# Row maxima 26 pairs ahead instead of 28, their turn two steps later, and a rearranged tail in an attention stage

## The chip, the cores and the metric

The kernel runs on one core of one Trainium2 chip. The metric is the device time of one execution in microseconds (us), as the median of several runs. Five engines matter: PE (matmuls), DVE (vector), ACT (scalar activations), POOL (GpSimd) and SP (which here only issues DMAs). Each works through its own instructions in order; semaphores hold them together.

## What is computed

The reference takes x of shape 2 x 2048 x 128 and applies three residual parts: half a feed-forward layer, an attention, and half the same feed-forward layer again.

```python
x = x + 0.5 * ffn(layernorm(x))     # 8 experts of 176, top 2, and a shared expert
x = x + attention(layernorm(x))     # 16 heads of 8, q and k normed and partly rotated
x = x + 0.5 * ffn(layernorm(x))

scores = einsum('bqhd,bkhd->bhqk', q, k)
attn = softmax(scores)              # over all 2048 keys
out = einsum('bqhk,bkhd->bqhd', attn, v) @ wo.T
```

## The kernel before

The stages are blocks, one behind the other, with a barrier of all engines between two of them: loads, norm, routing, first experts, q/k/v, attention, second experts. The change lies in the attention.

The two batches of 16 heads are 32 heads, each in two halves of 1024 queries: 64 units. A unit has 16 **steps**, one for each 128 keys, so there are 1024 steps. Step t does the following.

- PE makes two score tiles of 128 keys x 512 queries (line 1222, with the maxima's three bfloat16 parts as extra rows of q, so that the scores come out less their row's maximum).
- ACT exponentiates the two tiles (1156).
- PE weighs the values with the result of two steps earlier (1234). It writes the sums of a head into one bank, which ACT copies to `sums` at the second step of the next head (`keep_sums`, 1161), and SP stores in four DMAs (`store_group`, 1074). The first weighing of a head waits for that copy.

The maxima are found ahead of the steps. A **pair** r is two matmuls of 128 queries x 512 keys (1198) and one reduction on DVE over the 1024 columns (1269); 16 pairs make the maxima of one unit. Step t issues pair t + LEAD between its scores, two banks (`MRING`) of pairs can be under way, and the first LEAD pairs are issued ahead of the first step. When a unit's pairs are through, DVE takes the last maximum (1277), POOL splits it into three bfloat16 parts (1088 to 1094), PE turns the parts into rows (`turn_maxima`, 1212) at step TURN of the unit before the one that needs them, through the ring of three banks that the scores use too; ACT copies the rows out (1168), and SP writes them into q_head with a DMA of 6 KB (`place_maxima`, 1119). The first scores of a unit wait for that DMA.

```python
LEAD = PAIRS_OF_UNIT + 12        # 28
TURN = 9
TAIL_FROM = STEPS - LEAD + 1     # 997: the first step of the tail's own count
```

The **tail** is the work of class `Late` for the first batch, set beside the last steps, in which no pairs are left: PE projects the four blocks of attention output (1405, at 0 to 3 of the tail's count), DVE adds them to x and normalizes (1412 to 1467), PE turns each block (1476, `TAIL_TURNS`), ACT and DVE split it into a high and a low part (1481, 1486), PE makes the router's scores (1492, `TAIL_SCORES`) and turns them back two steps later (1506), ACT copies scores and logits (1500, 1513), DVE routes in a chain of small operations (1543 to 1577), PE turns the result (1583, `TAIL_COMB`), DVE copies it and SP stores it to `comb_rows` (1597).

At the very end the sums of the last head go out in four DMAs, two issued by ACT and two by POOL, and the barrier (recorded under line 1059) follows. The second experts' stage begins with SP's loads of `comb_rows` into `e_cw` (730), 256 KB for the first, which POOL's products (684) wait for, and, between them, with the load of the last heads' sums (1367, 1373).

Of the kernel before, what the change touches and what calls it, by code (L numbers as in the profile page):

```python
# [38 lines left out]
BH = BATCH * HEADS  # L39
# [7 lines left out]
PRIME = 1  # L47
# [27 lines left out]
def prime(eng, *sems):  # L75


    for s in sems:
        eng.sem_inc(s, PRIME)
# [904 lines left out]
def load_head(sp, q, k, q_rows, k_rows, loaded):  # L984

    for base in (HALF, 0):
        for part in range(3):
            first = PAIRS.index((part, 0))
            times = 3 - part
            rows = slice(base + first * HD, base + (first + times) * HD)  # L990
            same = q_rows[:, part, :].unsqueeze(0).broadcast_to([times, HD, SEQ])
            sp.dma_start(q[rows, :], same).then_inc(loaded, 16)
            sp.dma_start(k[rows, :], k_rows[:, 0:times, :].rearrange("d j t -> j d t")).then_inc(loaded, 16)
# [13 lines left out]
def attention_phase(nc, sem, kept, ps, v, identb, q, k, vals, q_rows, k_rows, qk_loaded, qk_stored,  # L1007
# [12 lines left out]
    PAIRS_OF_UNIT = 2 * TILES  # L1020
    STEPS = UNITS * KT
    ENTRIES = KT * CHUNKS + 1
    LEAD = PAIRS_OF_UNIT + 12
    TURN = 9
    WEIGH_AFTER = 2
    SRING = 3
    MRING = 2
# [1 line left out]
    HALF_BLK = BLK // 2  # L1029
    TAIL_FROM = STEPS - LEAD + 1  # L1030

    assert ENTRIES % SRING == 0 and (STEPS // KT) * PAIRS_OF_UNIT == STEPS and STEPS % MRING == 0
    assert PAIRS_OF_UNIT < LEAD < 2 * PAIRS_OF_UNIT
    max_scored = sem("at_max_scored")
# [9 lines left out]
    sums_kept = sem("at_sums_kept")  # L1044

    def turned_at(u):

        return 0 if u == 0 else 1 + (u - 1) * ENTRIES + CHUNKS * (TURN + 1)

    def entry(t, c):  # L1050

        u, g = divmod(t, KT)
        return 1 + u * ENTRIES + g * CHUNKS + c + (1 if g > TURN and u < UNITS - 1 else 0)

    def head_done(h):

        return (h + 1) * 2 * KT + PRIME

    with ExitStack() as tmp:
# [12 lines left out]
        def store_group(queue, h, j, stored=sums_stored):  # L1072
            halves = sum_rows[h].rearrange("d (a j t) -> j d a t", a=2, j=4)
            queue.dma_start(halves[j], sums[32 * j:32 * j + HD1, :].rearrange("d (a t) -> d a t", a=2)).then_inc(stored, 16)
# [39 lines left out]
        @block.sync  # L1114
        def _(sp):
            def place_maxima(u):
                h, half = divmod(u, 2)
                sp.wait_ge(exped, turned_at(u) + 1)
                sp.dma_start(q[h % BUFS][MROW:MROW + MR, half * SEQ // 2:(half + 1) * SEQ // 2], mrows[:]).then_inc(max_placed, 16)

            def store_sums(h):
                sp.wait_ge(sums_kept, h + 1 + PRIME)
                for j in range(4):
                    store_group(sp, h, j)

            def load(h):
                i = h % BUFS
                load_head(sp, q[i], k[i], q_rows[h], k_rows[h], qk_loaded[i])

            prime(sp, sums_stored)  # L1130
            for h in range(1, BUFS):
                load(h)
            for i in range(len(qk_stored)):
                sp.wait_ge(qk_stored[i], 16 * 2 * len(range(i, NB, len(qk_stored))))
            place_maxima(0)
            for h in range(BH):
                if h >= 1:
                    store_sums(h - 1)
                place_maxima(2 * h + 1)
                if h >= 1 and h - 1 + BUFS < BH:  # L1140
                    sp.wait_ge(weighed, head_done(h - 1))
                    load(h - 1 + BUFS)
                if h < BH - 1:
                    place_maxima(2 * h + 2)
                late.attention_sp(sp, h)
            late.store_comb(sp, 0)

        @block.scalar
        def _(act):
            def exps(t):  # L1150
                if t >= PROBS:
                    act.wait_ge(weighed, t - PROBS + 1 + PRIME)
                for c in range(CHUNKS):
                    n = entry(t, c)
                    act.wait_ge(scored, n + 1)
                    act.activation(prob[:, t % PROBS, c, :], ps[:, S + n % SRING, :], ACT.Exp).then_inc(exped, 1)  # L1156

            def keep_sums(h):
                act.wait_ge(weighed, head_done(h))
                act.wait_ge(sums_stored, 16 * SUM_DMAS * h + PRIME)  # L1160
                act.activation(sums[:], ps[:, O, :], ACT.Copy).then_inc(sums_kept, 1)  # L1161

            def keep_maxima(u):
                n = turned_at(u)
                act.wait_ge(scored, n + 1)
                if u:
                    act.wait_ge(max_placed, 16 * u)
                act.activation(mrows[:], ps[0:MR * TILES, S + n % SRING, 0:P], ACT.Copy).then_inc(exped, 1)

            prime(act, sums_kept)  # L1170
            keep_maxima(0)
            for t in range(STEPS):
                u, g = divmod(t, KT)
                exps(t)
                if g == TURN and u < UNITS - 1:
                    keep_maxima(u + 1)
                late.tail_act(act, t - TAIL_FROM, M)
                if t >= 2 * KT and t % (2 * KT) == WEIGH_AFTER - 1:
                    keep_sums(t // (2 * KT) - 1)
            keep_sums(BH - 1)  # L1180
            act.wait_ge(sums_kept, BH + PRIME)
            for j in (0, 1):
                store_group(act, BH - 1, j)
            for t in range(STEPS, TAIL_FROM + late.TAIL):
                late.tail_act(act, t - TAIL_FROM, M)

        @block.tensor
        def _(pe):
# [19 lines left out]
            def turn_maxima(u):  # L1208
                n = turned_at(u)
                free(n)  # L1210
                pe.wait_ge(max_split, (u + 1) * VSTEPS)
                pe.matmul(ps[0:MR * TILES, S + n % SRING, 0:P], mparts[u % BUFS][:].rearrange("p a t -> p (a t)"), identb[:],
                          start=True, stop=True).then_inc(scored, 1)

            def scores(t, c):
                u, g = divmod(t, KT)
                h, half = divmod(u, 2)
                n, at = entry(t, c), (2 * half + c) * BLK
                if g == 0 and c == 0:
                    pe.wait_ge(max_placed, 16 * (u + 1))  # L1220
                free(n)
                pe.matmul(ps[:, S + n % SRING, :], k[h % BUFS][0:KS, g * P:(g + 1) * P],  # L1222
                          q[h % BUFS][0:KS, at:at + BLK], start=True, stop=True).then_inc(scored, 1)
# [15 lines left out]
            prime(pe, weighed)  # L1239
            for r in range(LEAD):  # L1240
                for one in range(2):
# [3 lines left out]
            for t in range(STEPS + WEIGH_AFTER):  # L1245
                u, g = divmod(t, KT)
                for c in range(CHUNKS):
                    if t < STEPS:
                        scores(t, c)
                    if t + LEAD < STEPS:  # L1250
                        maxima(t + LEAD, c)
                if t >= WEIGH_AFTER:
                    weigh(t - WEIGH_AFTER)
                if g == TURN and u < UNITS - 1:
                    turn_maxima(u + 1)
# [33 lines left out]
class Late:  # L1289
# [335 lines left out]
            self.divide(pool, u - 52)  # L1625

    PROJECTS = (0, 1, 2, 3)
    TAIL_TURNS = (9, 10, 11, 12)
    TAIL_SCORES = (13, 14, 15, 16)
    TAIL_COMB = 28  # L1630
    TAIL = TAIL_COMB + 1

    def tail_pe(self, pe, at, M, max_reduced, steps):
        for blk in range(BPS):
            if at == self.PROJECTS[blk]:
                pe.wait_ge(max_reduced, steps - 1 if blk < 2 else steps)
                self.project(pe, blk, M + blk, BPS)
            if at == self.TAIL_TURNS[blk]:
                self.turn(pe, blk, M + blk, BPS)
            if at == self.TAIL_SCORES[blk]:  # L1640
                self.score(pe, blk, M + blk)
            if at == self.TAIL_SCORES[blk] + 2:
                self.turn_back(pe, blk, M + blk)
        if at == self.TAIL_COMB:
            self.turn_comb(pe, 0, M)

    def tail_act(self, act, at, M):
        for blk in range(BPS):
            if at == self.TAIL_TURNS[blk] + 1:
                self.keep_high(act, blk, M + blk)  # L1650
            if at == self.TAIL_SCORES[blk] + 1:
                self.keep_scores(act, blk, M + blk)
            if at == self.TAIL_SCORES[blk] + 3:
                self.keep_logits(act, blk, M + blk)
        if at == self.TAIL_SCORES[-1] + 3:
            self.exps_shared(act, 0)
        if at == self.TAIL_SCORES[-1] + 4:
            self.exps(act, 0)
# [271 lines left out]
```

## Time and profile before

| | |
|---|---|
| runs of the kernel, median of 3 | 1861.07 us (1859.72 to 1861.16) |
| the profiled execution | 1850.1 us, span of its instructions 1848.3 us |
| busy: PE, DVE, ACT, POOL | 94%, 87%, 80%, 21% of the span |
| attention | 379 to 1604 us, of which its tail from 1558 us |
| mean granted TensorE clock | 0.977 of full speed |

The profile is of one execution, taken by the hardware profiler. Times in it are microseconds from the span's first instruction. Matmuls on PE overlap, two of them in different rows of the array above all, so a PE that is busy isn't at its peak. A row of a timeline gives start, length, engine, line, operation, what is written and read, how many instructions were merged, and in brackets the idle time of the engine ahead of it and what ended it.

### The profile page before, as it was taken

The numbers are of one execution on the slowest core, as the hardware profiler recorded it, in microseconds if no ns is written. First come the engines' busy times: TensorE is split into PE (matmuls) and PEld (weight loads), VectorE is DVE, ScalarE is ACT, GpSimd is POOL, SyncE is SP. The second block draws the span as 40 slices with busy tenths as digits, with TensorE's granted clock in tenths as the row PEclk, the third lists the DMA queues.
The fourth block names the chain that finished last, engine by engine and source line by source line (L and its number), as shares of the span: only waits on it lengthen the run. The fifth ranks groups of instructions, "written<-read, shape, count | busy, mean of one in ns | idle before, by whom it ended". The sixth has DMA issues, their size and how long they took to land. (4 is left out here: it accounts for less than half of the span.)

```text
span 1848.3 us, 38632 instructions
## 1 busy us (share of the span) xinstructions
PE 1735.1 (94%) x14911; PEld 738.0 (40%) x14911; DVE 1604.6 (87%) x1965; ACT 1473.2 (80%) x2757; POOL 383.8 (21%) x561
## 2 busy tenths in 40 slices
PE   5699997879999999999999999999999999999998
PEld 3488776612222222222222222222222223377886
DVE  7566775689999999999999999999999999377665
ACT  3455564719999999999999999999999998756565
POOL 4366552310000000000000000000010000175665
PEclk9899998959999999999999999999999999999999
DMA  4464340220100010001000111010101110174542
GB/s 109 90 131 127 103 114 4 93 96 4 32 26 21 22 33 25 21 22 35 23 22 23 34 33 36 22 35 25 45 24 34 33 31 20 35 142 112 131 133 77
DMA packets 66612, 100.72 MB, mean 54 GB/s; under 512 B 12357, under 2 KB 34374, under 8 KB 65916
## 3 DMA queue, kind: packets, MB, share of 16 engines
q1 hardware_dynamic: 62150, 96.08, 19.6%
q10 hardware_dynamic: 4214, 2.13, 0.5%
q8 instruction: 117, 1.92, 0.4%
q14 instruction: 67, 0.55, 0.1%
q0 software_dynamic: 64, 0.04, 0.0%
HBM read 86.52 MB, written 11.30 MB: 53 GB/s over the span
## 5 line engine op out<-in xcount | busy, mean ns | idle before, releaser
L1269 DVE TENSOR_REDUCE at_mx<-ps 128x1 f32<-128x1024 f32 x1024 | 1169.4, 1215 | 12.7 <-PE ps L1198 12.3
L1156 ACT ACTIVATE at_prob<-ps 128x512 f32<-128x512 f32 x2048 | 1111.2, 596 | 66.4 <-PE ps L1222 45.7
L1234 PE MATMUL ps<-at_prob,vals 128*32 128x256 f32 x8192 | 655.0, 391 | 15.2 <-ACT at_sums L1161 15.2
L1198 PE MATMUL ps<-k_head,q_head 48*128 48x512 bf16 x2048 | 641.2, 389 | 14.3 <-PEq L795 7.8
L1222 PE MATMUL ps<-q_head,k_head 51*128 51x512 bf16 x2048 | 630.3, 382 | 5.0
L1234 PEld LDWEIGHTS ps<-at_prob,vals 128*32 128x32 f32 x8192 | 162.2, 108 | 428.5 <-ACT at_prob L1156 403.6
L684 POOL TENSOR_TENSOR e_part<-e_silu,e_cw 128x512 f32<-128x512 f32 (+1 forms) x208 | 268.0, 1290 | 205.6 <-ACT e_silu L655 98.4
L1222 PEld LDWEIGHTS ps<-q_head,k_head 51*128 51x128 bf16 x2048 | 130.1, 93 | 434.5 <-ACT at_prob L1156 404.4
L697 DVE TENSOR_TENSOR ps<-e_part,ps 128x512 f32<-128x512 f32 (+1 forms) x208 | 144.5, 695 | 146.6 <-POOL e_part L684 144.1
L1088 POOL TENSOR_TENSOR at_mparts<-at_neg,at_zero 128x8 bf16<-128x8 f32 x64 | 12.8, 200 | 1104.0 <-DVE at_neg L1277 1104.0
L655 ACT ACTIVATE e_silu<-ps 128x512 f32<-128x512 f32 (+1 forms) x208 | 124.2, 597 | 122.3 <-PE ps L611 119.8
L1198 PEld LDWEIGHTS ps<-k_head,q_head 48*128 48x128 bf16 x2048 | 127.2, 93 | 41.5 <-DVE at_mx L1269 32.3
L662 ACT ACTIVATE q_head<-ps 128x512 fp32r<-128x512 f32 (+1 forms) x156 | 93.2, 597 | 41.3 <-DVE ps L697 31.0
L703 DVE TENSOR_TENSOR q_head<-ps,q_head 128x512 fp32r<-128x512 f32 (+1 forms) x156 | 106.7, 684 | 3.4 <-ACT q_head L662 3.0
L611 PE MATMUL ps<-xnT_hi,wgate_hi 128*128 128x512 f32 x208 | 87.2, 419 | 14.9 <-ACT e_silu L655 9.6
L629 PE MATMUL ps<-q_head,wdown_hi 128*128 128x512 f32 (+1 forms) x312 | 98.1, 395 | 2.5 <-DVE q_head L703 2.4
L611 PE MATMUL ps<-xnT_lo,wgate_hi 128*128 128x512 f32 x208 | 82.1, 395 | 0.0
L611 PE MATMUL ps<-xnT_hi,wgate_lo 128*128 128x512 f32 x208 | 81.9, 394 | 0.0
L619 PE MATMUL ps<-xnT_hi,wup_hi 128*128 128x512 f32 x192 | 75.7, 394 | 0.0
L619 PE MATMUL ps<-xnT_lo,wup_hi 128*128 128x512 f32 x192 | 75.6, 394 | 0.0
L619 PE MATMUL ps<-xnT_hi,wup_lo 128*128 128x512 f32 x192 | 75.5, 393 | 0.0
L629 PEld LDWEIGHTS ps<-q_head,wdown_hi 128*128 128x128 f32 (+1 forms) x312 | 57.1, 187 | 20.1 <-issue 5.0
(256 smaller groups left out, 1197.8 us busy)
## 6 DMA issues: line engine op xcount, KB each, us to landing
e_cw<-comb_rows SPq DMA_DIRECT2D x80, 256.0 KB, 3.4
e_cw<-comb_rows SPq DMA_DIRECT2D x32, 224.0 KB, 3.3
e_cw<-comb_rows SPq DMA_DIRECT2D x32, 192.0 KB, 3.3
q_head<-q_rows SPq DMA_DIRECT2D x64, 96.0 KB
k_head<-k_rows SPq DMA_DIRECT2D x64, 96.0 KB
e_cw<-comb_rows SPq DMA_DIRECT2D x32, 160.0 KB, 3.0
e_cw<-comb_rows SPq DMA_DIRECT2D x48, 96.0 KB, 2.5
e_cw<-comb_rows SPq DMA_DIRECT2D x32, 128.0 KB, 3.2
```

Source lines behind the costliest of these rows:

```text
L611: last = pe.matmul(ps[:, gate_bank(n), :], wgate[wp][:, cols], xnT[xp][:, tokens], start=(m == 0), stop=(m == len(PASSES) - 1))
L619: last = pe.matmul(ps[:, UP + n % UPS, :], wup[wp][:, cols], xnT[xp][:, tokens], start=(m == 0), stop=(m == len(PASSES) - 1))
L629: last = pe.matmul(ps[:, Y, :], wdown[wp][0:rows[c], c, :], hidden[hp][n % HIDDENS][0:rows[c], :], start=(c == 0 and m == 0), stop=(c == C ...
L655: act.activation(silu[0:r, n % 2, :], ps[0:r, gate_bank(n), :], ACT.Silu).then_inc(silued, 1)
L684: pool.tensor_tensor(part[0:r, n % 2, :], silu[0:r, n % 2, :], cw[0:r, n % CW, :], ALU.mult).then_inc(weighted, 1)
L697: dve.tensor_tensor(ps[0:rows[c], UP + n % UPS, :], part[0:rows[c], n % 2, :], up, ALU.mult).then_inc(product, 1)
L703: dve.tensor_tensor(hidden[LO][n % HIDDENS][0:r, :], ps[0:r, UP + n % UPS, :], hidden[HI][n % HIDDENS][0:r, :].bitcast(F32), ALU.subtract) ...
L1156: act.activation(prob[:, t % PROBS, c, :], ps[:, S + n % SRING, :], ACT.Exp).then_inc(exped, 1)
L1198: made = pe.matmul(ps[:, M + 2 * (r % MRING) + one, :], q[h % BUFS][HALF:HALF + KR, tile * P:(tile + 1) * P], k[h % BUFS][HALF:HALF + KR, ...
L1222: pe.matmul(ps[:, S + n % SRING, :], k[h % BUFS][0:KS, g * P:(g + 1) * P], q[h % BUFS][0:KS, at:at + BLK], start=True, stop=True).then_inc ...
L1234: done_one = pe.matmul(ps[32 * j:32 * j + 32, O, half * HALF_BLK:(half + 1) * HALF_BLK], vals[h % BUFS][:, g, :], prob[:, t % PROBS, j // ...
L1269: dve.tensor_reduce(mx[u % BUFS][:, j // 2, j % 2:j % 2 + 1], ps[:, at:at + 2, :].rearrange("p a t -> p (a t)"), AX.X, ALU.max).then_inc(m ...
```

## The change

LEAD goes from 28 to 26 and TURN from 9 to 11, so that TAIL_FROM goes from 997 to 999. The tail's turns go from 9 to 12 of its count to 8 to 11, its scores from 13 to 16 to 11 to 14, its last turn from 28 to 26. Of the last head's four stores, one of ACT's two is issued by SP, behind the store of the routing's result.

```diff
@@ attention_phase
-    LEAD = PAIRS_OF_UNIT + 12
-    TURN = 9
+    LEAD = PAIRS_OF_UNIT + 10
+    TURN = 11
@@ sync
             late.store_comb(sp, 0)
+            sp.wait_ge(sums_kept, BH + PRIME)
+            store_group(sp, BH - 1, 1)
@@ scalar
             act.wait_ge(sums_kept, BH + PRIME)
-            for j in (0, 1):
-                store_group(act, BH - 1, j)
+            store_group(act, BH - 1, 0)
@@ class Late
-    TAIL_TURNS = (9, 10, 11, 12)
-    TAIL_SCORES = (13, 14, 15, 16)
-    TAIL_COMB = 28
+    TAIL_TURNS = (8, 9, 10, 11)
+    TAIL_SCORES = (11, 12, 13, 14)
+    TAIL_COMB = 26
     TAIL = TAIL_COMB + 1
```

## Rows read from the trace of the kernel before

**Rows 1.** The page's costliest groups: busy us, mean ns, idle ahead of it and releaser.

```profile
L1269 DVE TENSOR_REDUCE at_mx<-ps 128x1 f32<-128x1024 f32 x1024 | 1169.4, 1215 | 12.7 <-PE ps L1198 12.3
```

**Rows 2.** Windows: length; PE, PEld, DVE, ACT, POOL busy; granted clock; DMA share, GB/s.

```profile
380.00:400.00 20.00, 17.23 (x35) 2.12 (x34) 20.00 (x18) 0.00 (x0) 0.00 (x0) 0.50 0.20 74
...
600.00:1000.00 400.00, 393.35 (x4214) 103.14 (x4218) 397.80 (x371) 383.90 (x731) 20.13 (x99) 1.00 0.08 26
...
1558.00:1604.00 46.00, 45.50 (x391) 17.61 (x387) 23.39 (x81) 36.49 (x75) 4.20 (x6) 1.00 0.01 3
```

**Rows 3.** DVE's timeline over one head.

```profile
1026.61 14.79 DVE L1269 TENSOR_REDUCE at_mx<-ps 128x1 f32<-128x1024 f32 x13
1041.58 3.53 DVE L1269 TENSOR_REDUCE at_mx<-ps 128x1 f32<-128x1024 f32 x3 [0.19 <-PE ps L1198]
...
1045.11 18.19 DVE L1269 TENSOR_REDUCE at_mx<-ps 128x1 f32<-128x1024 f32 x16
1063.21 0.16 DVE L1277 TENSOR_REDUCE at_neg<-at_mx 128x8 f32<-128x16 f32 x1
```

**Rows 4.** PE's timeline, the same head, from its step 24 on.

```profile
1027.77 0.39 PE L1222 MATMUL ps<-q_head,k_head 51*128 51x512 bf16 x1
1027.88 0.39 PE L1198 MATMUL ps<-k_head,q_head 48*128 48x512 bf16 x1
...
1029.99 0.22 PE L1212 MATMUL ps<-identb,at_mparts 128*24 128x128 bf16 x1
...
1032.60 0.39 PE L1222 MATMUL ps<-q_head,k_head 51*128 51x512 bf16 x1
...
1037.03 0.39 PE L1222 MATMUL ps<-q_head,k_head 51*128 51x512 bf16 x1
...
1039.24 0.39 PE L1222 MATMUL ps<-q_head,k_head 51*128 51x512 bf16 x1
...
1040.34 0.64 PE L1234 MATMUL ps<-at_prob,vals 128*32 128x256 f32 x8 [0.49 <-ACT at_sums L1161]
```

**Rows 5.** DVE's timeline at the start of the attention.

```profile
379.85 21.17 DVE L1269 TENSOR_REDUCE at_mx<-ps 128x1 f32<-128x1024 f32 x18 [5.15 <-PE ps L1198]
...
417.12 1.22 DVE L1269 TENSOR_REDUCE at_mx<-ps 128x1 f32<-128x1024 f32 x1 [0.78 <-PE ps L1198]
418.80 2.36 DVE L1269 TENSOR_REDUCE at_mx<-ps 128x1 f32<-128x1024 f32 x2 [0.46 <-PE ps L1198]
```

**Rows 6.** SP's timeline behind the turn at 1029.99.

```profile
1030.71 0.78 SPq L1119 DMA_DIRECT2D q_head<-at_mrows  x1
```

**Rows 7.** Line 1074, the sums' stores: ns min/median/max of an issue, and landing.

```profile
L1074 SPq DMA_DIRECT2D sum_rows<-at_sums x124: 746/800/1007, 453.0 to 1559.9; - x124
...
DMA to landing us min/median/max: 1.9/2.0/2.1
```

**Rows 8.** The chain that ended last, first piece of the next stage.

```profile
1607.32 4.22 DMA e_cw<-comb_rows
```

**Rows 9.** PE's timeline in the tail.

```profile
1575.96 0.66 PE L1476 MATMUL ps<-ident,at_xn 128*128 128x128 f32 x4
```

**Rows 10.** DVE's timeline in the tail.

```profile
1571.59 2.14 DVE L1467 TENSOR_SCALAR at_xn<-x,at_small 128x128 f32<-128x128 f32 x8
...
1578.64 0.69 DVE L1486 TENSOR_TENSOR xnT_lo<-ps,xnT_hi 128x512 fp32r<-128x512 f32 x1 [0.80 <-ACT xnT_hi L1481]
...
1594.87 0.29 DVE L1543 TENSOR_REDUCE at_top<-logits 128x16 f32<-128x128 f32 x1 [10.47 <-ACT logits L1513]
```

**Rows 11.** The DMA queues' timelines around the end of the attention.

```profile
1603.96 2.51 ACTq L1074 DMA_DIRECT2D sum_rows<-at_sums  x2
...
1604.10 1.38 SPq L1597 DMA_DIRECT2D comb_rows<-at_combT  x2
...
1604.24 1.34 POOL L1074 DMA_DIRECT2D sum_rows<-at_sums  x2 [30.73 <-ACT at_sums L1161]
...
1608.71 0.60 SPq L1367 DMA_DIRECT2D at_den<-sum_rows  x1
```

## The prediction

> **What bounds the kernel now.** I read the page first, then the windows by stage, then the timelines of one head of the attention, of its start and of its tail. On the page VectorE's costliest group is one line, the maxima's reduction L1269: 1169 us busy with 12.7 us of idle time ahead of it, nearly all of it behind the maxima's matmuls on PE [rows 1]. The windows say which stage that is: from 600 to 1000 us DVE is busy 397.8 of 400 us, ACT 383.9; in the tail (1558 to 1604) PE is busy 45.5 of 46 us and DVE only half [rows 2]. So 1024 reductions in a row set the pace of the attention, and after the last of them the steps that are left run at PE's pace.
>
> What counts now is the pace itself. In one half-head 16 reductions take from 1045.11 to 1063.21, which is 18.10 us or 1.131 each. The other half has a hole: 13 reductions that begin at 1026.61 should let the next begin at 1026.61 + 13 x 1.131 = 1041.31, but it begins at 1041.58, so 0.27 us are lost once per head [rows 3]. PE's timeline says why. Steps 28 to 34 of a head, counted from its first, run from 1032.60 to 1039.24, 6 steps of 1.107: here PE doesn't wait for DVE, it is behind and catches up, by 1.131 - 1.107 = 0.024 us a step. Two things put it behind: the maxima's turn on PE (L1212, step 25 of the head, at 1029.99, with the copy on ACT that the ring waits for), and the first weighing of a new head, which waits 0.49 us for ACT to copy the old head's sums (step 34, at 1040.34). Before the turn PE is level with DVE: at 1027.77 it has scored, and the maxima that come with it start 0.11 later [rows 4]. So the hole in DVE is what the sums' wait leaves over after PE's reserve is used up.
>
> **The change, part by part.**
>
> *26 pairs ahead instead of 28.* Step t goes with maxima t + 28 now and with t + 26 then, so every step comes two reductions sooner, while the reductions themselves stay where they are. At the end 26 steps are left to run without maxima instead of 28. That takes away 2 x 1.131 = 2.26 us. At the start two of the reductions move from the stretch ahead of the steps, where 18 took from 379.85 to 401.02 or 1.176 each [rows 5], to the paced one: 2 x (1.176 - 1.131) = 0.09 us less. No instruction is added or removed.
>
> *The turn at step 11 instead of 9.* TURN + LEAD stays 37, so the turn sits behind the same maxima as before and neither DVE's small reduction nor GpSimd's four splits are asked for sooner. What moves is its place in the head: steps 11 and 27 instead of 9 and 25. From the turn at 27 to the wait for the sums at 34 PE has two steps fewer to catch up, so its reserve is 2 x 0.024 = 0.048 us smaller, and the hole in DVE goes from 0.27 to about 0.32. Heads 1 to 31 have it: 31 x 0.048 = 1.49 us more. If PE had the reserve back already at step 32, this term would be 0; if all the delay that the turn puts on PE were left, the hole could be larger by what PE regains in the seven steps, 7 x 0.024 = 0.17, or 5.2 us in all. I take 1.49, because the 1.107 steps go on right up to the wait.
>
> The copied row must also be back in q_head before the next unit's first scores: turn at 1029.99, issue on SP at 1030.71 [rows 6], first scores at 1037.03. Now that is 7.04 us; with two steps less 7.04 - 2 x 1.107 = 4.83. SP issues 0.72 us after the turn, so the DMA may take 4.11 us. Its landing stands in no row. The nearest are the sums' stores, 18 KB, with 1.9 to 2.1 us [rows 7], and at the far end a first load of the next stage, 256 KB, with 4.22 [rows 8]. The row is 6 KB on an idle queue, so I take 2.0: 2.1 us to spare, cost nothing. SP has nothing else queued at steps 11 and 27 that could not wait: the next head's loads are issued behind it, as before, and come two steps later in the head but at the same maxima, so the pairs that need them see no difference.
>
> *Tail turns and scores.* The tail's own count starts two steps later (step 999 for 997). Turns at 8 to 11 of it are steps 1007 to 1010 (1006 to 1009 before), scores at 11 to 14 are steps 1010 to 1013 as before, and the comb's turn is step 1025 as before. So PE has the same work in nearly the same order, two plain steps shorter, and DVE's chain starts at the same point of it. Block 0's turn now comes at 1575.96 [rows 9] and would come one step sooner, near 1574.86. The eight normalizations run 1571.59 to 1573.73, so block 0's four are done at about 1572.7: 2.2 us of cover. The low part of block 0 is done at 1579.33, 3.4 us behind its turn; its scores would come three steps behind the turn, some 5.1 us: covered by 1.7. DVE then waits 10.47 us for the logits [rows 10], so the routing starts as much sooner as PE does. If one of these covers were gone PE would stand still, and the 2.26 would shrink by what is missing.
>
> *Last sums on three queues.* ACT issues two stores now, 1603.96 to 1606.47; SP's two comb stores end at 1605.48 and GpSimd's two at 1605.58. The next stage starts at 1607.32 [rows 8, 11], behind a barrier that all engines must reach. With one store less ACT is done near 1605.2. SP gets a third, behind the comb: at 0.80 us, the median of the sums' stores on its queue [rows 7], it ends near 1606.3. So by the rows the last arrival is at most 0.19 us sooner; from below the gain is nothing, if GpSimd's end is the real last one. I take 0.10. The load of these sums is issued at 1608.71, a store issued by 1605.5 with 2 us to landing is there by 1607.6, so the load doesn't wait. The Trainium skill (DMA: Bandwidth & Descriptors, Issuing engines are not separate DMA queues) says that spreading DMAs over engines saves only the sequencer's time to issue them, and (SWDGE vs HWDGE vs iDMA) that GpSimd's are written by software. By that, GpSimd would still be writing when its issue is booked as over and the gain would be 0, with a sum of 0.86 us less. No row here shows when GpSimd is really done.
>
> **The sum.** -2.26 - 0.09 + 1.49 - 0.10 = -0.96 us. The profiled execution took 1850.1 us (span 1848.3), 11 us less than the median of the runs, 1861.07. All terms are waits and issue times of one stage, so I carry them over as they are: 1861.07 - 0.96 = 1860.1.
>
> **The rivals.**
>
> *The hole doesn't grow.* If PE's small delay is absorbed elsewhere, only -2.26 - 0.09 - 0.10 = -2.45 is left: 1858.6. For it: ACT has 4% of idle time in the paced stretch. Against it: the unbroken 1.107 steps. Chance 0.20.
>
> *The clock.* From 380 to 400 us the granted clock is 0.50, the lower of the two levels (1.2 GHz); the first weighing steps fall in that stretch and cost DVE idle times of 0.78 and 0.46 us [rows 2, 5]. If the rise keeps its place in time while the steps start two sooner, two more steps run at 1.2 GHz for about 1.24 us: -0.96 + 1.24 = +0.28, 1861.3. If it comes with the steps, nothing changes. The Trainium skill (TensorE: Matmul & The Clock Gate, What's actually happening) has the throttled state as the default, released by activity; by that the rise would come with the steps, and no row here shows what it follows. Chance of the later rise, or of a like loss in the tail: 0.16.
>
> *The row lands late* (the other side). If the row of maxima takes the 4.22 us of [rows 8] and not 2.0, each of 63 units stands still for 4.22 - 4.11 = 0.11 us: +6.9 - 0.96 = +5.9, 1867.0. It decides from a landing of 4.11 us on. Against it: 6 KB, a free queue, 1.9 to 2.1 for larger stores. Chance 0.05, and 0.03 for the hole at its upper bound (+5.2 - 2.45 = +2.8, 1863.8) or more.
>
> *The barrier was ACT's alone.* If ACT's second store was all that held it and SP's third costs nothing, 1606.47 - 1605.2 = 1.27 is gained; with the first rival -2.35 - 1.27 = -3.6, 1857.5. Chance 0.06.
>
> *The tail gives it back.* A wait in the tail takes the two steps: -0.09 + 1.49 - 0.10 = +1.3, 1862.4. The covers of 1.7 and 2.2 us speak against it. Chance 0.06.
>
> **How the numbers follow.** My forecast has 0.44, for 1860.1, about what -0.96 comes to within a few tenths. 0.2% is 3.7 us, about what a measurement of this kernel can tell from no change; all cases but the late row, and the ACT case with luck, lie inside it. So same 0.82; faster 0.10 (the ACT case, and something in the next stage's first loads that I can't price); slower 0.08 (the late row; the upper bound of the hole, 2.8 us, is over the mark only with another loss beside it). For the range I leave out the late row and the far end of the ACT case: 1857.2 to 1862.8, which holds the clock's case and the tail's.
>
> **What would show it.** Right: reductions from 379.9 on still at 1.131, DVE's idle before L1269 grown from 12.7 to about 14 us, each head's hole at 0.24 instead of 0.19 of shown idle; first scores two pairs earlier; about 2.2 us less between the last reduction and the barrier; no wait of L1222 for a DMA. Wrong: a wait of the first scores of a unit, PE idle before the tail's transposes or scores, a barrier that comes more than 0.3 us sooner behind the sums' copy, or a changed first 30 us of the next stage, where loads and not PE set the pace.

## The result, and the profile after

The changed kernel takes 1854.66 us, the median of 20 executions (1851.87 to 1856.87), against 1859.38 for the kernel before (20 executions, 1854.35 to 1862.67). The ratio is 0.9977, 95% interval 0.9969 to 0.9984: 0.23% faster, a little over the forecast's 0.2% mark, and the time is below its range. A second set (c2) gave 0.9986 (0.9971 to 1.0), and e1, which differs from after in the last stores alone, 0.9993 (0.9979 to 1.0007).

The profiled execution took 1855.92 us (span 1854.1). That is more than the 1850.1 of the profiled execution of before, so the spans can't be compared. The attention can. First the page of after, the group that answers to [rows 1], and the window from 600 to 1000 us, which answers to that of [rows 2]:

```profile
L1270 DVE TENSOR_REDUCE at_mx<-ps 128x1 f32<-128x1024 f32 x1024 | 1167.8, 1216 | 13.3 <-PE ps L1199 13.1
```

```profile
600.00:1000.00 400.00, 392.93 (x4213) 102.89 (x4209) 397.28 (x372) 384.24 (x731) 20.11 (x99) 1.00 0.08 26
```

The idle time ahead of the reductions grew by 0.6 us, their busy time fell by 1.6. (The 31 holes, one for each head behind the first, have 7.6 us of idle time where they had 6.2, as forecast; the wait ahead of the first reduction is 0.6 shorter.) The reductions set the pace as before. VectorE's timeline over one head of after answers to [rows 3]:

```profile
851.39 12.53 DVE L1270 TENSOR_REDUCE at_mx<-ps 128x1 f32<-128x1024 f32 x11
864.15 5.75 DVE L1270 TENSOR_REDUCE at_mx<-ps 128x1 f32<-128x1024 f32 x5 [0.24 <-PE ps L1199]
869.82 0.16 DVE L1278 TENSOR_REDUCE at_neg<-at_mx 128x8 f32<-128x16 f32 x1
869.90 18.19 DVE L1270 TENSOR_REDUCE at_mx<-ps 128x1 f32<-128x1024 f32 x16
```

The hole now comes after 11 reductions, not 13, and shows 0.24 us of idle time instead of 0.19, both as forecast. But look at what stands behind it. In [rows 3] the three reductions behind the hole take from 1041.58 to 1045.11, 3.53 us; three at 1.131 with the small reduction's 0.076 would be 3.47. Here five take 5.75, against 5.73 so worked out. TensorE's timeline, against [rows 4], shows the turn at step 27 and the same wait for the sums:

```profile
1148.29 0.22 PE L1213 MATMUL ps<-identb,at_mparts 128*24 128x128 bf16 x1
...
1156.51 0.64 PE L1235 MATMUL ps<-at_prob,vals 128*32 128x256 f32 x8 [0.49 <-ACT at_sums L1163]
```

The attention can be cut at instructions that all the kernels have. In the table "start" runs from the first reduction to reduction 33, "paced" from there to the end of the last one, "tail" from there to the start of the last copy of the sums on ACT, and "barrier" from this start to the first matmul of the next stage (L611). Reductions are counted from 0. Times are us, from one profiled execution of each kernel.

| kernel | LEAD (pairs ahead), TURN | start | paced | tail | barrier |
|---|---|---|---|---|---|
| before | 28, 9 | 40.10 | 1140.01 | 43.38 | 4.01 |
| after | 26, 11 | 39.93 | 1139.82 | 40.98 | 4.00 |
| after, second profile (c2) | 26, 11 | 40.99 | 1139.77 | 40.98 | 4.00 |
| e5 | 28, 11 | 40.10 | 1140.93 | 43.38 | 4.01 |
| e3 | 26, 9 | 42.64 | 1139.04 | 40.71 | 4.01 |
| e4 | 26, 11, old tail | 39.94 | 1139.62 | 41.13 | 5.57 |
| e8 | 24, 12 | 40.87 | 1137.86 | 38.86 | 4.01 |

From before to after the stage is 2.75 us shorter (0.15%): 0.17 at the start, 0.19 in the paced stretch, 2.40 in the tail. The forecast had +1.49 in the paced stretch. Of its 0.19 nothing stands in the usual head, which takes 36.69 us in both; the one head with VectorE's reciprocal (L1379 of before) goes from 38.53 to 38.28.

### The profile page after: what moved, and what is told of

Read it like the earlier page. It is cut to its first block and busy times, and to the rows that moved or that the text cites. A ratio compares the mean times of both kernels' runs of the same rounds, so it can differ in the third digit from the quotient of the medians.

```text
span 1854.1 us, 38632 instructions
## 1 busy us (share of the span) xinstructions
PE 1748.6 (94%) x14911; PEld 750.5 (40%) x14911; DVE 1602.9 (86%) x1965; ACT 1473.6 (79%) x2757; POOL 383.8 (21%) x561
## 3 DMA queue, kind: packets, MB, share of 16 engines
q10 hardware_dynamic: 4187, 2.12, 0.4%
## 5 line engine op out<-in xcount | busy, mean ns | idle before, releaser
L611 PE MATMUL ps<-xnT_hi,wgate_hi 128*128 128x512 f32 x208 | 87.5, 421 | 15.2 <-ACT e_silu L655 9.8
L611 PE MATMUL ps<-xnT_lo,wgate_hi 128*128 128x512 f32 x208 | 82.3, 395 | 0.0
L611 PE MATMUL ps<-xnT_hi,wgate_lo 128*128 128x512 f32 x208 | 81.9, 394 | 0.0
```

The costliest lines, as they stand in the source:

```text
L611: last = pe.matmul(ps[:, gate_bank(n), :], wgate[wp][:, cols], xnT[xp][:, tokens], start=(m == 0), stop=(m == len(PASSES) - 1))
```

## The experiments

Medians are of the executions given in brackets; the ratio is to the kernel before, run on the same chip in turn. Three kernels are the given ones again: c1 and c1b are the kernel before, c2 the changed one.

### The edits taken apart: e1, e2, e4

e1 is the changed kernel with its old last stores; e2 is the kernel before with the new ones (the same edit the other way round).

```diff
-            sp.wait_ge(sums_kept, BH + PRIME)
-            store_group(sp, BH - 1, 1)
-            store_group(act, BH - 1, 0)
+            for j in (0, 1):
+                store_group(act, BH - 1, j)
```

> LEAD, TURN and the tail's counts as in the changed kernel, the last sums issued as before (two by ACT). Theory A (the gain is two reductions less ahead of the steps, the stores give nothing): first reduction to last sums copy 1220.7 us as in the changed kernel, 4.0 us from the copy to the next stage, time that of the changed kernel within noise, 2.5 to 3 us under the kernel before. Rival B (the stores on three queues carry what the two profiles don't show, some 1.5 us): 1.5 us slower than the changed kernel.

> The kernel before with only the last sums on three queues. Theory A: the same as before within 0.3 us in the profile, 4.0 us from the last sums copy to the next stage. Rival B: 1.5 us faster than before.

e1: 1855.41 us (12), ratio 0.9993 (0.9979 to 1.0007), barrier 4.02. e2: 1854.93 (12), 0.9990 (0.9974 to 1.0006), barrier 4.01. With the table's 4.00 and 4.01 that makes four profiles, two with each form of the stores, within 0.02 us. By the profiles the store edit is worth nothing; the times of e1 and e2, one with each LEAD, can't be told apart.

e4 is the changed kernel with the old numbers of the tail.

```diff
-    TAIL_TURNS = (8, 9, 10, 11)
-    TAIL_SCORES = (11, 12, 13, 14)
-    TAIL_COMB = 26
+    TAIL_TURNS = (9, 10, 11, 12)
+    TAIL_SCORES = (13, 14, 15, 16)
+    TAIL_COMB = 28
```

> LEAD 26 and TURN 11 with the tail's old counts (turns 9 to 12, scores 13 to 16, comb 28), so that scores and comb come two steps later than in the changed kernel. Theory A: first reduction to last sums copy unchanged at about 1220.7, but the routing's result is ready two steps (2.2 us) later, so the time from the sums copy to the next stage grows from 4.0 by 1.3 to 2.2 us: most of the gain of the two pairs is given back. If the tail's counts don't matter: 4.0 us as in the changed kernel, same time.

1855.37 us (12), ratio 0.9991 (0.9976 to 1.0005). The tail takes 41.13, which is 2.25 under before: the two intervals alone. The barrier takes 1.57 longer. The timeline of e4, all engines and queues, says why:

```profile
1608.89 0.60 ACT L1163 ACTIVATE at_sums<-ps 128x512 f32<-128x512 f32 x1 [0.76 <-PE ps L1235]
...
1611.01 0.42 DVE L1591 COPY at_combT<-ps 72x256 f32<-72x256 f32 x1 [0.50 <-PE ps L1584]
1611.46 1.38 SPq L1598 DMA_DIRECT2D comb_rows<-at_combT  x2
1612.88 0.80 SPq L1074 DMA_DIRECT2D sum_rows<-at_sums  x1
```

The same stretch of after:

```profile
1608.99 0.60 ACT L1163 ACTIVATE at_sums<-ps 128x512 f32<-128x512 f32 x1 [0.76 <-PE ps L1235]
1609.30 0.42 DVE L1591 COPY at_combT<-ps 72x256 f32<-72x256 f32 x1 [0.92 <-PE ps L1584]
1609.62 1.68 ACTq L1074 DMA_DIRECT2D sum_rows<-at_sums  x1
1609.75 1.38 SPq L1598 DMA_DIRECT2D comb_rows<-at_combT  x2
1609.89 1.34 POOL L1074 DMA_DIRECT2D sum_rows<-at_sums  x2 [28.38 <-ACT at_sums L1163]
1611.17 0.80 SPq L1074 DMA_DIRECT2D sum_rows<-at_sums  x1
1612.96 1.29 SPq L730 DMA_DIRECT2D e_cw<-comb_rows  x3
```

With the old numbers the comb is copied 2.1 us behind the sums' copy instead of 0.3, and SP's stores, queued behind it, hold the barrier. So the tail edit is hardly a gain in itself (0.15 in the tail): it keeps 1.57 of the two intervals' 2.25 from being given back. The last 0.80 us on SP in e4 are the sums' store that the change moved there; without it SP would be done at 1612.84 and not at 1613.68. So the old numbers with the old stores should give back less, which wasn't run.

### The hole: e5 and e3

e5 is the kernel before with TURN 11; e3 is the changed kernel with TURN 9.

```diff
-    TURN = 9
+    TURN = 11
```

> The kernel before with TURN 11 alone (LEAD 28, old tail, old stores); the turn then stands two pairs further behind its maxima than in either kernel. Theory A (the gain is LEAD's): hole 1.45 with nothing after it, as in the changed kernel, first reduction to last sums copy 1223 us as before, time as before. Rival C (the later turn gains by itself): 1.5 us or more under 1223. Theory D (LEAD 28 has, in some executions, a longer stretch at the low clock in the attention): a part of its executions lies over 1860 us with a lower mean clock, as with the kernel before; under theory A alone they lie where the changed kernel's do.

> The changed kernel with TURN back at 9, so that the turn stands two pairs sooner behind the maxima that it needs. Theory A (where the turn stands in the head costs nothing net: a larger hole at the sums' wait is followed by a shorter interval): first reduction to last sums copy within 0.5 us of 1220.7, holes of 1.40 and 1.18 as before; the splits on GpSimd end about when PE comes to the turn, so a wait of up to 0.1 us for each of 63 units may show on PE. Theory of the prediction (the turn's delay costs 0.048 us a head): 1.5 us faster than the changed kernel. Rival C (the later turn is what gains): slower by 1.5 us or more.

e5: 1857.31 us (12), ratio 0.9993 (0.9977 to 1.0008). e3: 1855.61 (12), 0.9990 (0.9975 to 1.0004). The times tell nothing apart; the paced stretch does. The later turn costs 0.92 us at LEAD 28 (1140.01 to 1140.93) and 0.78 at LEAD 26 (1139.04 to 1139.82). The shorter lead gives back 1.11 at TURN 11 and 0.97 at TURN 9. So the theory of the prediction in e3's text has about half of its 1.5 us, and from the first reduction to the last sums e3 is longer than after all the same (1222.39 against 1220.74 us), by a start with a longer low clock, 42.64. For e5 this sum is 1224.41, so theory A's 1223 is missed by what the turn costs. VectorE's timeline of e5:

```profile
848.88 14.79 DVE L1269 TENSOR_REDUCE at_mx<-ps 128x1 f32<-128x1024 f32 x13
863.90 3.53 DVE L1269 TENSOR_REDUCE at_mx<-ps 128x1 f32<-128x1024 f32 x3 [0.24 <-PE ps L1198]
867.35 0.16 DVE L1277 TENSOR_REDUCE at_neg<-at_mx 128x8 f32<-128x16 f32 x1
```

This is the forecast's hole (0.24) at the lead of before, with the 3.53 us behind it as in before. The typical distances between reductions around the hole, in us, with the sums of a head's two halves (16 distances each):

| kernel | hole | the two behind it | half with the hole | other half |
|---|---|---|---|---|
| before | 1.403 | 1.176, 1.142 | 18.50 | 18.185 |
| e5 | 1.450 | 1.175, 1.142 | 18.55 | 18.175 |
| after | 1.453 | 1.142, 1.130 | 18.51 | 18.18 |
| e3 | 1.378 | 1.141, 1.131 | 18.43 | 18.23 |
| e9 | 1.474 | 1.140, 1.131 | 18.53 | 18.175 |
| e10 | 1.405 | 1.141, 1.131 | 18.46 | 18.25 |

So at TURN 11 what LEAD gives back stands right behind the hole: 0.046 a head. The first of those distances ends with the first reduction of the next unit, and the second begins with it; there VectorE has a second wait (for the maxima of three units ago, line 1266) beside that for the matmul.

The same can be read on TensorE's side. Its reserve is the time from the end of a pair's matmuls to the start of its reduction (medians of the heads, matmul ends as the profile models them). At the last pair ahead of the hole it is 0.33 us in before, 0.29 in e5 and 0.28 in after. At the last pair ahead of the head's first turn it is 0.34 in before, 0.35 in after and 0.30 in e3.

### That second wait: e9 and e10

Both are the kernel before with this wait asked for sooner, by VectorE's own order: e9 one reduction sooner, e10 eight.

```diff
-                if j == 0 and u >= BUFS:
-                    dve.wait_ge(max_found, u - BUFS + 1)
+                if j == PAIRS_OF_UNIT // 2 and BUFS <= u + 1 < UNITS:
+                    dve.wait_ge(max_found, u - BUFS + 2)
```

(e9 has `j == PAIRS_OF_UNIT - 1`.)

> The kernel before, with DVE's second wait of a unit's first reduction (for the buffer of maxima, long free) placed one reduction sooner. Theory E (in the kernel before the hole at the sums' wait ends at a unit's boundary, and DVE, which has no lead left there, pays for that second wait: 1.176 and 1.142 us after the hole where 1.142 and 1.131 follow with LEAD 26): the intervals after the hole become 1.142 and 1.131, 0.045 us a head, 1.4 us less from first reduction to last sums copy than 1223.4. Rival (what follows the hole has to do with how far PE is behind): 1.176 and 1.142 stay.

> The kernel before, with VectorE's second wait of a unit's first reduction asked for eight reductions sooner, where the reductions wait for nothing; no other edit. Theory (the wait costs only where VectorE has nothing in reserve, which it has not just behind the sums' wait; the moved wait of the run before sat on the very reduction that ends the hole, which then began 0.14 us behind its matmul in place of 0.07): the hole stays at 1.40, the intervals behind it go from 1.176 and 1.142 to 1.142 and 1.131, so 0.045 us a head, 31 heads, 1.4 us less in the attention: first to last reduction 1178.7 for 1180.1 in the kernel before. Rival (the end of the hole is set by TensorE alone, and what is saved behind it is lost in the next hole): the hole grows by the 0.045 that the intervals lose, and the stage keeps its 1180.1. The time is expected 0.1% under the kernel before at most, which the interval may not tell from no change; the intervals of the profile decide.

e9 took 1855.98 us in one execution. The two distances fell to 1.140 and 1.131, but the hole grew to 1.474 and nothing was gained (paced 1141.17; some 0.7 of it are due to 3.4 us at the lower clock, from 1189.0 on, which the other profiles don't have). In e9 the moved wait sits on the very reduction that ends the hole: this one begins 0.14 us behind its matmuls' end, and 0.07 in before. So the wait costs 0.07 us on the reduction for which VectorE stands waiting, against 0.046 one reduction later, and the experiment had only moved it to a worse place.

e10 took 1857.45 us (10), ratio 0.9996 (0.9980 to 1.0012). Its timeline:

```profile
868.57 3.49 DVE L1269 TENSOR_REDUCE at_mx<-ps 128x1 f32<-128x1024 f32 x3 [0.19 <-PE ps L1198]
871.97 0.16 DVE L1277 TENSOR_REDUCE at_neg<-at_mx 128x8 f32<-128x16 f32 x1
872.05 18.26 DVE L1269 TENSOR_REDUCE at_mx<-ps 128x1 f32<-128x1024 f32 x16
```

The hole stays as in before ([0.19]) and the stretch from its end to the small reduction's successor falls from 3.53 to 3.48: the wait was what made it long. But the other half takes 18.26 instead of 18.19. There the distance that follows TensorE's turn at step 9 goes from 1.131 to 1.175, and the moved wait, two reductions on, adds some 0.02. So the expectation's first theory held for the hole and the gain was lost all the same. While VectorE stood in its wait, TensorE gained 0.045 us on it; without that TensorE comes to the turn at step 9 with less reserve (0.30 instead of 0.34 us between its end and the reduction) and VectorE waits there. First to last reduction take 1182.65 us, not 1178.7; the profile has c1's longer low clock at the start (41.22), and c1 takes 1181.88.

### Shorter leads: e6, e7, e8

The same constants again, LEAD one or two further down, the turn and the tail moved with them. e6 has LEAD 25 and TURN 12, e7 24 and 13, e8 24 and 12. The edit of e8, against the changed kernel (e6's tail lies one below that of the changed kernel):

```diff
-    LEAD = PAIRS_OF_UNIT + 10
-    TURN = 11
+    LEAD = PAIRS_OF_UNIT + 8
+    TURN = 12
-    TAIL_TURNS = (8, 9, 10, 11)
-    TAIL_SCORES = (11, 12, 13, 14)
-    TAIL_COMB = 26
+    TAIL_TURNS = (6, 7, 8, 9)
+    TAIL_SCORES = (9, 10, 11, 12)
+    TAIL_COMB = 24
```

> One more step of the same change: LEAD 25, TURN 12, tail turns 7 to 10, scores 10 to 13, comb 25. Theory A (one reduction's interval for each step of LEAD, as long as the row of maxima is back in time, with 1.0 us to spare here, and block 0 is normalized in time, with 1.1 us to spare): first reduction to last sums copy 1.1 us shorter than the changed kernel, 1219.6; 4.0 us from there to the next stage. If the row is late: waits of the first scores of a unit on the DMA, and longer.

> LEAD 24 and TURN 13, tail turns 6 to 9, scores 9 to 12, comb 24. The row of maxima has 2.62 us from the turn to the first scores of its unit and needs 0.72 to its issue and some 2.0 to land. Rival of the prediction (the row lands late): waits of about 0.1 us on a DMA at the first scores of 63 units; PE has less reserve at the sums' wait too, so holes of 1.5 us or more, and the 2.2 us that two steps of LEAD bring are lost or more than lost. If the row lands in 1.8 us or less: no such wait, first reduction to last sums copy 1218.6 us at equal clock.

> LEAD 24 with TURN 12, so that the row has one step more than in the kernel with TURN 13 and the turn stands one pair sooner behind its maxima. Theory A: 2.2 us shorter than the changed kernel from first reduction to last sums copy at equal clock (1218.5); block 0's turn comes when its normalization has just ended, so PE may wait some tenths there once.

e6: 1853.07 us (12), ratio 0.9979 (0.9962 to 0.9996); tail 39.86, 1.12 less again, paced 1140.00; with a start of 41.91 the sum to the last sums is 1221.77 and not 1219.6. e7: 1861.43 (10), 1.0014 (1.0001 to 1.0028), paced 1147.43. e8: 1853.25 (8), 0.9964 (0.9948 to 0.9980), the lowest ratio, though its interval overlaps those of e6 and after, with 1217.59 us from the first reduction to the last sums against 1220.74 in after. Of the 3.15 us, 2.12 are the tail's two steps. 1.96 come from the paced stretch and 0.94 go back at the start. In the paced stretch the hole is 1.404: behind its second turn TensorE keeps 0.21 us of reserve where after keeps 0.14. What of this is the turn's later place and what LEAD's was not taken apart.

e7 is the rival of the late row. From its turn to the first scores of a unit there are only 2.76 us, the wait for the row included, and its waits between 600 and 1400 us hold a line that after does not have:

```profile
PEld ps L1223 <- DMA q_head<-at_mrows: 24.9, 44, 0.8
```

SP's issue and TensorE's weight load at one unit's beginning:

```profile
857.50 0.79 SPq L1119 DMA_DIRECT2D q_head<-at_mrows  x1
```

```profile
859.54 0.09 PEld L1223 LDWEIGHTS ps<-q_head,k_head 51*128 51x128 bf16 x1 [0.57 <-DMA q_head<-at_mrows]
```

From the issue to the release of the scores are 2.04 us; the forecast had taken 2.0 for this landing. One step sooner, in e8, the row is there in time.

### The same kernels again: c1, c1b, c2

> The kernel before again, for a second profile of it. Theory A: first reduction to last sums copy 1223.5 within 0.5 us whatever the total, so that the spread of the totals lies ahead of the attention, in code that the change doesn't touch. Theory D: when the total lies over 1860 us, the attention is longer by some 5 us, with a longer stretch at the low clock.

> The kernel before, a third profile, to the same question: theory A 1223.5 us within 0.5 in the attention whatever the total, theory D some 5 us more in it when the total lies over 1860 us.

> The changed kernel again beside the kernel before on one chip. Theory A (2.75 us in the attention, the rest of the measured difference is the spread of the executions): first reduction to last sums copy 1220.7 us as long as the low clock ends as early as in the first profile, and a ratio of about 0.9985. If the change is worth more than its stage shows: ratio 0.9977 again.

c1 took 1862.39 us, c1b 1855.82; c2 1856.15 (12), ratio 0.9986 (0.9971 to 1.0). The first maxima's matmul comes at 378.80 in the profiled execution of before, at 388.87 in c1 and at 383.56 in c1b: 10 us between executions of one and the same kernel, ahead of the attention. c1 also has the low clock longer at the start: from its first reduction to reduction 33 it takes 41.22 us, c1b 40.10. To the last sums c1 takes 1225.27 us and c1b 1223.36: theory A holds for c1b, and c1, the longer one, is 1.8 over it, not the 5 of theory D.

## Why the prediction was wrong

**The two intervals (-2.26).** Right: e4 has 2.25 less in the tail, after 2.40.

**The start (-0.09), and the clock's rival.** -0.17 in the first profile of after. There the granted clock rose at 424.2 us, 7.6 behind the first scores, and at 418.3 in before, 7.8 behind: the rise came with the steps. In c2 it came 10.0 us behind them, and VectorE's timelines of the two differ as the rival said, after first and c2 second:

```profile
423.18 1.23 DVE L1270 TENSOR_REDUCE at_mx<-ps 128x1 f32<-128x1024 f32 x1 [0.79 <-PE ps L1199]
424.78 4.62 DVE L1270 TENSOR_REDUCE at_mx<-ps 128x1 f32<-128x1024 f32 x4 [0.37 <-PE ps L1199]
```

```profile
420.08 1.23 DVE L1270 TENSOR_REDUCE at_mx<-ps 128x1 f32<-128x1024 f32 x1 [0.78 <-PE ps L1199]
422.06 1.23 DVE L1270 TENSOR_REDUCE at_mx<-ps 128x1 f32<-128x1024 f32 x1 [0.76 <-PE ps L1199]
423.89 3.49 DVE L1270 TENSOR_REDUCE at_mx<-ps 128x1 f32<-128x1024 f32 x3 [0.61 <-PE ps L1199]
```

It costs 1.06 us (40.99 against 39.93) where 1.24 was estimated, in one of the four profiles with this start (after, c2, e1, e4). It doesn't belong to the change: in c1, the kernel before, the rise came at 432.7 us, 12.1 behind the first scores. The forecast took the low level of the steps from a window that ends at 400 us; in before they begin at 410.53, with the clock low until 418.3. The Trainium skill (TensorE: Matmul & The Clock Gate, What's actually happening) lets activity release the clock; the first profile agrees in that the rise came soon behind the steps, and the second shows that the steps alone don't fix the moment here.

**The hole (+1.49).** This is the step that failed: the prediction took 31 x 0.048 us of larger holes for 1.49 us more time, with every other interval left at 1.131. The hole itself was right (0.24 for 0.19 us of idle time, and e5, the later turn by itself, makes the half-head 0.047 longer), yet the paced stretch became 0.19 shorter, and the later turn alone costs 0.92 (e5), not 1.49. The forecast counted TensorE's reserve on one side of the head only. Two things on the other side pay the 0.048 a head back. First, with LEAD 28 the hole ends one reduction before a unit's first, which has a second wait; VectorE, just out of the hole, has nothing to hide it behind and loses 0.046. With LEAD 26 this reduction comes three behind the hole, by which time TensorE's matmuls end 0.15 us ahead of it, and the wait is hidden (distances 1.142 and 1.130 in after, 1.175 and 1.142 in e5). The rows of before showed the loss: the 3.53 us in [rows 3]. Second, such a gain lasts only if TensorE has the reserve for its next turn. At step 9 it has not: e10 takes the wait away and gives the 0.045 back there, and e3's other half is 18.23 where 18.18 is usual. At step 11 it has two steps more, the same 0.048. Thus TURN moved reserve from one stretch of the head to the other, and LEAD freed what the first stretch needed less. The first part is shown by e5, e9 and e10, the second by e10 and by e3's other half. But e3's head as a whole is 0.03 us shorter than that of before: its hole is 0.025 shorter, with a reserve of 0.36 where before has 0.33. There the turn at step 25 finds a reserve of 0.47 and not 0.39, two pairs sooner and right behind the small reduction, which holds VectorE up; that this is the reason wasn't tested. That the first rival's number (no growth, -2.45) came near the stage's -2.75 is no merit of its reason, since the hole did grow.

**The row of maxima.** Covered, as forecast: no wait for it in after, and the landing of 2.04 us in e7 makes the estimate good.

**Tail turns and scores.** The covers held: block 0's turn comes at 1582.86, 2.2 us behind its normalizations, and its scores at 1587.93, 1.7 behind its low part. The logits' wait is 8.04 us now, against the 10.47 of [rows 10]:

```profile
1600.52 0.29 DVE L1544 TENSOR_REDUCE at_top<-logits 128x16 f32<-128x128 f32 x1 [8.04 <-ACT logits L1514]
```

That the comb would otherwise have held the barrier, 1.57 us, wasn't in the forecast.

**The last stores (-0.10).** 0, the lower bound. In e4 the next stage's first load follows SP's last issue by 0.75 us (1613.68 to 1614.43). In after SP is done at 1611.97, so by SP the load could have gone at 1612.72; it went at 1612.96. If that distance carries over, SP isn't the last there, and ACT was done sooner still (1611.30). The Trainium skill (DMA: Bandwidth & Descriptors, SWDGE vs HWDGE vs iDMA) has the descriptors of GpSimd's DMAs computed by software. That GpSimd is still at work on them when its issue is booked as over would fit the unchanged 4.00 us, but no run here took GpSimd's stores away, so it is argued and not shown.

**The sum and its base.** By the profiles -2.75 us, 0.15%, where -0.96 was forecast: the hole's +1.49 makes up nearly all of the difference, 1.79 us. That is a third of the 5.44 from the forecast 1860.1 to 1854.66, and alone it would have stayed inside the range. The base is another third: the three executions that the forecast started from had a median of 1861.07, the twenty 1859.38, 1.69 less. The rest, 4.72 between the medians less the stage's 2.75, is 1.97 us, which no profile of the stage shows. By the ratios, 0.9977 is 1.5 us more gain than the stage's, 0.9986 is about its number and e1's 0.9993 less than it. One observation stays open: of 116 timed executions of the kernel before 43 took over 1860 us, of 88 with LEAD 26 or less (after, e1, e3, e4, e6, e8, c2) none; e7, with its late row, is left out. Of the other kernels with LEAD 28, e2 has 2 of 12, e5 2 of 12 and e10 4 of 10. The two profiles of such long executions (c1, and e10 with 1862.79) have a late start of the attention and a longer low clock in it, but either alone is also found with LEAD 26 (e1 began its maxima at 387.46, e3 had the longer low clock), and why the two should not meet there no run tells.

## What to carry to other kernels

Where two engines run nearly level, keep an account of the reserve of the faster one over the whole period, at each place where it is spent; a cost added at one place may be paid by a wait that another place no longer has to show. Read the distances between the bottleneck's instructions, not only its booked idle time: here 0.046 us a head stood in no idle column. When a lead is shortened, the fixed offsets of the code behind it must follow, or a queue elsewhere (here SP's, behind the comb) gives most of the gain back (1.57 of 2.25 us in e4).

## What the runs showed of the hardware that was not expected

What a second semaphore wait ahead of a VectorE reduction costs, for a semaphore reached long before, depends on how early the reduction's matmuls end. Where VectorE stood waiting for them, the reduction began 0.14 instead of 0.07 us behind their end (e9 against before). Where they ended 0.15 us ahead of it or more, the distances show no cost (after; the moved wait of e10 in the half with the hole). And one and the same code reached its attention stage between 378.8 and 388.9 us, with the granted clock changing between its two levels, 1.2 and 2.4 GHz, ahead of it at moments that differ (the last fall came at 370.5 us in before, 375.3 in c1b and 378.0 in c1); the 10 us are several times what the change itself is worth.
